# Attention block: operands through DRAM rows two heads ahead, and the fourth exp scaled in place for the transposes to add

**Trace summary.** How to read it: one execution, slowest core, us unless ns; L and a number is a source line. 1 busy time by engine, 2 the same in 40 slices (tenths; PEclk the granted TensorE clock), 3 DMA queues, 4 the chain that set the end, 5 groups by cost and what they waited for, 6 DMA issues and landing times.

```text
span 1634.7 us, 25054 instructions
## 1 busy us (share of the span) xinstructions
PE 1318.3 (81%) x7040; PEld 832.5 (51%) x7040; DVE 1181.2 (72%) x1831; ACT 983.0 (60%) x2612; POOL 763.7 (47%) x935
## 2 busy tenths in 40 slices
PE   4358887899779886898869997799877988789885
PEld 3125454556446554565535554465545655456563
DVE  1356796688768885787957887678876788678873
ACT  1156675666657665656647675566666666576670
POOL 0135445445535553553545464445544445364560
PEclk9569898999879987899988998899988999899997
DMA  4243334434244333433434442443334334344410
GB/s 134 54 104 87 72 87 97 94 71 114 47 104 94 89 96 77 92 81 75 101 78 91 94 101 64 104 94 76 98 70 94 83 89 104 64 92 94 110 34 16
DMA packets 101159, 139.74 MB, mean 85 GB/s; under 512 B 17160, under 2 KB 51080, under 8 KB 101008
## 3 DMA queue, kind: packets, MB, share of 16 engines
q1 hardware_dynamic: 100992, 137.90, 37.1%
q10 hardware_dynamic: 16, 0.02, 0.0%
HBM read 15.15 MB, written 4.21 MB: 12 GB/s over the span
## 4 chain that ended last, share of the span: by engine, by line
PE 39%; SPq 24%; DVE 18%; issue 10%; DMA 4%; ACT 4%; POOL 1%; DVEq 0%; ACTq 0%; POOLq 0%
PE aux L964 29%; PE scores L964 10%; SPq L415 6%; SPq L394 5%; DVE nmax L857 5%; SPq L395 5%; SPq L402 4%; DMA queries<-stage 4%; DVE probs L824 3%; ACT probs L648 2%; SPq L408 2%; DVE stats L735 1%; DVE xh L750 1%; DVE stage L897 1%; SPq L384 1%
## 5 line engine op out<-in xcount | busy, mean ns | idle before, releaser
L502 POOL TENSOR_SCALAR probs<-probs,coef 128x512 f32<-128x512 f32 x768 | 568.0, 761 | 545.5 <-DVE coef L819 545.5
L648 ACT ACTIVATE probs<-scores,nmax 128x512 f32<-128x512 f32 x1024 | 694.4, 693 | 176.5 <-DVE nmax L857 148.5
L857 DVE TENSOR_REDUCE nmax<-scores 128x2 f32<-128x1024 f32 x512 | 618.7, 1219 | 225.6 <-PE scores L964 217.9
L964 PE MATMUL scores<-keys,queries 128*128 128x512 f32 x1024 | 416.1, 494 | 133.6 <-DMA queries<-stage 98.7
L964 PE MATMUL aux<-ident,probs 128*128 128x128 f32 x3072 | 424.9, 293 | 25.9 <-DVE stage L897 10.0
L964 PEld LDWEIGHTS aux<-ident,probs 128*128 128x128 f32 x3072 | 377.6, 152 | 83.9 <-issue 41.3
L964 PEld LDWEIGHTS scores<-keys,queries 128*128 128x128 f32 x1024 | 177.7, 205 | 273.4 <-issue 202.8
L557 ACT ACTIVATE AT<-aux 128x512 f32<-128x512 f32 x256 | 154.2, 602 | 215.2 <-PE aux L964 213.7
L824 DVE SCALAR_TENSOR_TENSOR probs<-probs,coef 128x512 f32<-128x512 f32 x256 | 236.7, 925 | 5.8 <-POOL probs L502 5.8
L648 ACT ACTIVATION_READ_ACCUMULATOR probs<-scores,nmax 128x1 f32 x1024 | 215.9, 211 | 0.0
L516 POOL TENSOR_TENSOR q4m<-q,M 128x512 f32<-128x512 f32 x128 | 159.8, 1269 | 95.0 <-DMA M<-ohT 95.0
(11 more groups left out here) (125 smaller groups left out, 981.7 us busy)
## 6 DMA issues: line engine op xcount, KB each, us to landing
queries<-stage SPq DMA_DIRECT2D x512, 128.0 KB, 2.7
q<-qT SPq DMA_DIRECT2D x256, 64.0 KB, 2.2
M<-ohT SPq DMA_DIRECT2D x128, 128.0 KB
keys<-kT SPq DMA_DIRECT2D x128, 128.0 KB, 2.7
xn<-x SPq DMA_DIRECT2D x8, 512.0 KB, 4.6
rules<-ohT SPq DMA_DIRECT2D x256, 4.0 KB
xs<-x SPq DMA_DIRECT2D x8, 512.0 KB, 5.5
out<-xh SPq DMA_DIRECT2D x8, 512.0 KB, 3.6
```

Source lines behind the costliest of these rows:

```text
L502: last = nc.gpsimd.tensor_scalar(e, e, coef[:, h % 2, t, s:s + 1], 1.0, ALU.mult, ALU.mult)
L648: e = nc.scalar.activation(probs[:, w % 2, t, s, :], tile[:, n, :], ACT.Exp, bias=nmax[:, w % 2, t, s:s + 1], accum_out=den[:, w % 2, t, s ...
L857: nc.vector.tensor_reduce(nmax[:, w % 2, t, s0:s0 + 2], tile[:], X, ALU.max, negate=True).then_inc(nmax_ready, 1)
L964: return nc.tensor.matmul(out_, lhs, rhs, start=start, stop=stop, **kw)
```

**Old kernel.**

| | before |
|---|---|
| time, median of 3 runs (lowest to highest) | 1635.36 us (1630.25 to 1641.29) |
| the profiled execution's own time | 1636.58 us |
| span of the profile | 1634.7 us |
| TensorE busy (PE), share of the span | 1318.3 us, 81% |
| TensorE weight loads (PEld) | 832.5 us, 51% |
| VectorE (DVE) | 1181.2 us, 72% |
| ScalarE (ACT) | 983.0 us, 60% |
| GpSimd (POOL) | 763.7 us, 47% |
| mean granted TensorE clock | 0.904 of full speed |
| queue of SyncE (SPq): packets, moved, share of 16 engines' span | 100992, 137.90 MB, 37.1% |

**Task.**

```python
H, D, R, S, K = 8, 32, 6, 2, 2
q, k = heads(h @ Wq), heads(h @ Wk)
v = (h @ Wv).reshape(b, t, H, 2 * D)
scores = softmax(einsum('hbtd,dn->hbtn', q, Wgate))
w, idx = top_k(scores, K)                  # two of the four routed slots
full = onehot(idx + S, w / sum(w)); full[..., :S] = 1 / S
rw = full / sum(full); mask = rw != 0
qe = einsum('hbtd,hde->hbte', q, Wq_exp) * mask    # one per slot r
ke = einsum('hbtd,hde->hbte', k, Wk_exp) * mask
attn = softmax(einsum('rbqhd,rbkhd->rbhqk', qe, ke) / D ** 0.5)
o = einsum('rbhqk,rbkhd->rbqhd', attn, v * mask)
o = einsum('rbthd,rbth->bthd', o, rw) * silu(h @ Wg)
x = x + ga * (o @ Wo)
x = x + gb * ternary(norm(x)) @ (ternary(weight) + rram).T
```

**Patch.** q, the low and high parts of k, and the masks of a batch are stored to three DRAM tensors once a batch (at heads 6 and 7 of the batch before), and q4, masks, rules and keys are loaded from there: q4 by one transfer in the place of four, the rules by two in the place of four. Keys, queries and rules have four buffers in the place of two. The steps PREPARES prepare a head two heads before its scores, in the place of one: heads 2 to 7 in the first six heads, none in the seventh, the next batch's heads 0 and 1 in the eighth; the products "qx" move in BESIDE with them. VectorE multiplies the fourth exp by its coefficient in its place, in the same steps as it added it before, and waits for the coefficients and no longer for GpSimd; TensorE waits for both and transposes and adds all four.

```diff
+PREPARES = ((2,), (3,), (4,), (5,), (6,), (7,), (), (H, H + 1))
+DEPTH = 4
-SUMS = SLOTS - 1
+SCALED = SLOTS - 1
...
-    (0, 0): [("AT", 6, 0, -1)], (0, 2): [("qx", 1, 0), ("v", 0, 0)], (0, 3): [("AT", 6, 1, -1)],
+    (0, 0): [("AT", 6, 0, -1)], (0, 2): [("qx", 2, 0), ("v", 0, 0)], (0, 3): [("AT", 6, 1, -1)],
...
-    (7, 5): [("AT", 5, 3, 0)], (7, 7): [("PV", 2, 0)],
+    (7, 5): [("AT", 5, 3, 0), ("qx", 1, 1)], (7, 7): [("PV", 2, 0)],
...
-        keys = sb("keys", [P, 2, T], F32R)
-        queries = sb("queries", [P, 2, SLOTS, T], F32R)
+        keys = sb("keys", [P, DEPTH, T], F32R)
+        queries = sb("queries", [P, DEPTH, SLOTS, T], F32R)
-        rules = sb("rules", [P, 2, T], BF16)
+        rules = sb("rules", [P, DEPTH // 2, 2, T], BF16)
+
+        q_rows = nc.dram_tensor("q_rows", (NB, HID, T), F32, kind="Internal").ap()
+        k_rows = nc.dram_tensor("k_rows", (NB, HID, 2, T), F32, kind="Internal").ap()
+        mask_rows = nc.dram_tensor("mask_rows", (NB, 3 * H * NE, T), BF16, kind="Internal").ap()
...
-                                 ohT[row:row + NE, :].rearrange("e (o t) -> e o t", o=1).broadcast_to((NE, D, T))
-                                 ).then_inc(masks_loaded[h % 2], 16)
+                                 rows_in(mask_rows, b, 3 * NE * h + NE * n, NE).rearrange("b e (o t) -> (b e) o t", o=1)
+                                 .broadcast_to((NE, D, T))).then_inc(masks_loaded[h % 2], 16)
...
-                    sp.dma_start(rules[group, 0, :], ohT[row:row + NE, :]).then_inc(rules_loaded[h % 2], 16)
-                    sp.dma_start(rules[group, 1, :], ohT[first + 2 * NE:first + 3 * NE, :]
-                                 ).then_inc(rules_loaded[h % 2], 16)
+                    sp.dma_start(rules[rule_rows(h % 2, n), h % DEPTH // 2, :, :],
+                                 mask_rows[bass.ds(b, 1), 3 * NE * h:3 * NE * (h + 1)].rearrange(
+                                     "b (k e) t -> (b e) k t", e=NE)[:, n::2 - n, :]).then_inc(rules_loaded[h % DEPTH], 16)
...
-                for g in range(HG):
-                    sp.dma_start(q4[D * g:D * (g + 1), h % 2, :], qT[rows, h // HG, :]).then_inc(q4_loaded[h % 2], 16)
+                sp.dma_start(q4[:, h % 2, :], rows_in(q_rows, b, D * h, D).broadcast_to((HG, D, T))
+                             ).then_inc(q4_loaded[h % 2], 16)
...
-                                 kT[rows, h // HG, :, :].bitcast(F32)).then_inc(keys_loaded[h % 2], 16)
+                                 rows_in(k_rows, b, D * h, D).rearrange("b d p t -> (b d p) t")
+                                 ).then_inc(keys_loaded[h % DEPTH], 16)
...
+                    if w == H - 2 and after:
+
+                        taken(sp, i, kind, ("q", KC - 1, 1))
+                        store_rows(q_rows, i + 1, qT[:], q_stored)
+                        taken(sp, i, kind, ("oT", 1))
+                        sp.dma_start(mask_rows[bass.ds(i + 1, 1)].rearrange("b r t -> (b r) t"), ohT[:]
+                                     ).then_inc(masks_stored, 16)
+                        sp.wait_ge(q_stored, (i + 1) * 16 + 16)
...
+                    for rel, h in prepares(kind, w):
+                        scores_are_past(rel, h)
+                        load_rules(i + rel, h)
+                        load_keys(i + rel, h)
+                    if w < H - 1:
+                        for rel, h in prepares(kind, w + 1):
+                            load_for_masking(rel, h)
+                    for rel, h in prepares(kind, w):
                         taken(sp, i, kind, ("qx", h, rel))
                         load_queries(h)
...
-                def mix(h, t):
-
-                    acc = probs[:, h % 2, t, 0, :]
-                    return nc.vector.scalar_tensor_tensor(acc, probs[:, h % 2, t, SUMS, :],
-                                                          coef[:, h % 2, t, SUMS:SLOTS], acc, ALU.mult, ALU.add)
+                def scale_last(h, t):
+
+                    slot = probs[:, h % 2, t, SCALED, :]
+                    return nc.vector.tensor_scalar(slot, slot, coef[:, h % 2, t, SCALED:SLOTS], None, ALU.mult)
...
-                            dve.wait_ge(scaled, (i + rel) * (H * QT) + (h * QT + t + 1))
-                            mix(h, t).then_inc(mixed, 1)
+                            if t == 0:
+                                dve.wait_ge(coef_ready, (i + rel) * H + (h + 1))
+                            scale_last(h, t).then_inc(scaled_last, 1)
...
-                        pe.wait_ge(mixed, b * (H * QT) + (n * QT + t + 1))
+                        pe.wait_ge(scaled, b * (H * QT) + (n * QT + t + 1))
+                        pe.wait_ge(scaled_last, b * (H * QT) + (n * QT + t + 1))
                         for k in range(QT):
-                            for s in range(SUMS):
+                            for s in range(SLOTS):
                                 last = mm(ps[:, P * k:P * (k + 1)], probs[:, n % 2, t, s, P * k:P * (k + 1)],
-                                          ident[:], s == 0, s == SUMS - 1, is_transpose=True)
+                                          ident[:], s == 0, s == SLOTS - 1, is_transpose=True)
```

More of the change, by code:

```diff
@@ L65, in kind_at, with prepares @@
     return {-1: "pre", 0: "first", NB - 1: "last", NB: "tail"}.get(i, "mid")
+def prepares(kind, w):
+    scores, _, after = KINDS[kind]
+    return [divmod(n, H) for n in PREPARES[w % H] if (scores if n + H * (w // H) < H else after)]
 def mixing(w):
@@ L276, in build @@
         masks_loaded = [sem("masks_loaded_even"), sem("masks_loaded_odd")]
-        rules_loaded = [sem("rules_loaded_even"), sem("rules_loaded_odd")]
+        rules_loaded = [sem(f"rules_loaded{k}") for k in range(DEPTH)]
         q4_loaded = [sem("q4_loaded_even"), sem("q4_loaded_odd")]
-        keys_loaded = [sem("keys_loaded_even"), sem("keys_loaded_odd")]
-        queries_loaded = [sem("queries_loaded_even"), sem("queries_loaded_odd")]
+        keys_loaded = [sem(f"keys_loaded{k}") for k in range(DEPTH)]
+        queries_loaded = [sem(f"queries_loaded{k}") for k in range(DEPTH)]
+        q_stored = sem("q_stored")
+        k_stored = sem("k_stored")
+        masks_stored = sem("masks_stored")
         k_low = sem("k_low")
@@ L311, in build @@
         scaled = sem("scaled")
-        mixed = sem("mixed")
+        scaled_last = sem("scaled_last")
         xq_ready = sem("xq_ready")
@@ L316, in build @@
         pool_passed = sem("pool_passed")
+        sp_passed = sem("sp_passed")
         FIRST_DMAS, LATER_DMAS = 4, 5
-        MASKS, RULES, Q4, KEYS, QUERIES = 16 * S, 16 * 2 * S, 16 * HG, 16 * 2, 16 * 2 * SLOTS
+        MASKS, RULES, Q4, KEYS, QUERIES = 16 * S, 16 * S, 16, 16 * 2, 16 * 2 * SLOTS
         def rule_rows(a, n):
@@ L325, in build, with loads @@
         block = ctx.enter_context(nc.Block())
-        def loads(i, h, each):
-            return i * (each * H // 2) + each * (h // 2 + 1)
+        def loads(i, h, each, depth=2):
+            return i * (each * H // depth) + each * (h // depth + 1)
         def aux_is_full(eng, i, kind, item):
@@ L378, in load_gate, with rows_in, load_masks @@
                              ).then_inc(gate_loaded, 16)
-            def load_masks(h):
+            def rows_in(a, b, first, n, step=1):
+                return a[bass.ds(b, 1), first:first + n * step:step]
+            def load_masks(b, h):
                 for n in range(S):
-                    row = 3 * NE * h + NE * n
                     sp.dma_start(M[:, h % 2, n, :],
-                                 ohT[row:row + NE, :].rearrange("e (o t) -> e o t", o=1).broadcast_to((NE, D, T))
-                                 ).then_inc(masks_loaded[h % 2], 16)
@@ L388, in load_rules @@
-            def load_rules(h):
-                first = 3 * NE * h
+                                 rows_in(mask_rows, b, 3 * NE * h + NE * n, NE).rearrange("b e (o t) -> (b e) o t", o=1)
+                                 .broadcast_to((NE, D, T))).then_inc(masks_loaded[h % 2], 16)
+            def load_rules(b, h):
                 for n in range(S):
-                    row = first + NE * n
-                    group = rule_rows(h % 2, n)
-                    sp.dma_start(rules[group, 0, :], ohT[row:row + NE, :]).then_inc(rules_loaded[h % 2], 16)
-                    sp.dma_start(rules[group, 1, :], ohT[first + 2 * NE:first + 3 * NE, :]
-                                 ).then_inc(rules_loaded[h % 2], 16)
@@ L398, in load_q4 @@
-            def load_q4(h):
-                rows = slice(D * (h % HG), D * (h % HG + 1))
-                for g in range(HG):
-                    sp.dma_start(q4[D * g:D * (g + 1), h % 2, :], qT[rows, h // HG, :]).then_inc(q4_loaded[h % 2], 16)
-            def load_keys(h):
-                rows = slice(D * (h % HG), D * (h % HG + 1))
+                    sp.dma_start(rules[rule_rows(h % 2, n), h % DEPTH // 2, :, :],
+                                 mask_rows[bass.ds(b, 1), 3 * NE * h:3 * NE * (h + 1)].rearrange(
```

(104 more changed lines are left out.)

**Forecast.** Bound: the DMA queue in a batch's first three heads, then TensorE. 163 us of TensorE at 92% busy gives 177 us a batch, 1525 us over eight; kept boundary wait and low clock make it 1560 us, range 1510 to 1635.

**After the run.** Change in run time: +3.1%.

The kernel after takes 1689.12 us (median of 4 runs, 1683.73 to 1691.77) against 1637.13 us for the kernel before beside it: a ratio of 1.0313, 95% interval [1.0284, 1.0343]. It is slower by 3.1%, outside the range that was given.

A forecast was written before the change was run, and what follows sets the result against it.

The forecast's parts named there:

- the queue holds the first heads, and would leave the path: First three heads of a batch: SyncE's issues, 24% of the span, bound them; most of that share would go.
- each head is prepared two heads ahead, with some 20 us more for a landing: All heads: earlier preparation gives each landing some 20 us more before TensorE waits for it.
- a third of the wait at the batch boundary stays: Batch boundary: a third of the wait is kept, as two heads now load after the stores.
- a batch would fall to some 177 us: Whole batch: 163 us of TensorE at full clock, kept 92% busy, gives 177 us from 191.2, 14 less.
- the transposes cost 16 to 18 us a batch: TensorE: 128 more transposes a batch take 18 us, some 16 us at full clock.
- VectorE's part would halve: VectorE: 30.0 us a batch become a one-input scaling, perhaps half; little counts, as VectorE is not the bound.
- The rival named: First heads: queue never the real limit, transposes added in full, no gap closed, about 1730 us; slower given 0.14.

The follow-up runs named there:

- the rows alone: The kernel after with the fourth exp as before (VectorE adds it to the first, TensorE transposes three): 1643.54 us against 1634.64, ratio 1.0047.
- the fourth exp's change alone: The kernel before with only the fourth exp changed: VectorE scales it in place, TensorE transposes and adds four; 1648.56 us against 1634.64, ratio 1.0095.
- the last kernel: The kernel after with head 0's queries, then head 2's q4 and masks, issued ahead of the store of k's end: 1595.62 us against 1637.69.

**Why the prediction was wrong.**

The main cause: the change opened a new stall where one batch passes into the next. Take the stretch from head 7's "qx" product (from whose staged result a head's queries are loaded) to the next head 0's. It grew from 25.5 to 35.3 us a batch (means of six batches), and TensorE's idle time in it from 6.2 to 13.9, while the whole batch grew by 7.2, from 192.4 to 199.6. The change prepares two heads there in the place of one. SyncE issues in order: a store of k, the rules and keys of two heads, head 0's queries, head 1's, and only then the q and masks of head 2. Head 0's queries were issued 6.7 us after they were staged, as late as in the kernel before (6.8 us). But now ScalarE, in order too, stood 7.39 us with head 1's result, because there is one stage buffer and head 0's queries had not left it; TensorE stood 7.64 us behind ScalarE's exps, and 6.25 us more for head 2's masked queries, whose q and masks came last. With SyncE's order at that place alone changed, head 0's queries and head 2's q and masks ahead of the end of that store, the boundary took 24.7 us, with 3.9 of them idle on TensorE, and the kernel 1595.62 us in place of 1689.12, with all added transposes in it. That lies within the predicted range.

The Trainium skill's "DMA: Bandwidth & Descriptors", section "Anatomy of one DMA — SWDGE (gpsimd) path", says that a wait for a semaphore happens on the issuing sequencer before the transfer is sent. The trace shows the same on SyncE's queue: in the kernel after, SyncE waits 69.7 us in 8 waits for the store of k, and no later transfer of its queue is issued meanwhile.

- That the queue holds the first heads, and would leave the path: right behind the boundary. SyncE's share of the chain that ended last fell from 24% to 8%, and TensorE's wait for queries from 98.7 us in all to 9.3. With the rows alone, the stretches from head 0 to 1 and from 1 to 2 became 3.4 and 3.2 us shorter. At the boundary the wait passed to ScalarE, which waits 66.0 us in 8 waits for queries to leave the stage buffer.
- That each head is prepared two heads ahead, with some 20 us more for a landing: this does not hold for head 0 of a batch. By the diff it is prepared in head 7, one head before its scores, as it was; and the store of k and head 1's loads now share that one head.
- That a third of the wait at the batch boundary stays: the step that failed in direction. The stores and two heads' loads were named, and no order of SyncE's issues was followed through. It would have shown two "qx" products three steps apart on one stage buffer, with a landing between them, and head 2's q and masks behind all of it. TensorE's idle time there more than doubled, from 6.2 to 13.9 us. With the rows alone, and no transposes added, the boundary took 36.3 us and the kernel 1643.54 us, ratio 1.0047, so the rows gained nothing on balance.
- That a batch would fall to some 177 us, with TensorE's other work shrinking from 161.96 us to 147 at full clock, 16 us of transposes added, and TensorE busy for 92% of the time: the step that failed in size. In the batch of 200.4 us TensorE was busy for 173.3 us in place of 163; less the 11.2 us that the transposes took more, that is 162.1, no less than before. The mean granted clock rose only from 0.904 to 0.917; with the rows alone it was 0.891, with the fourth exp's change alone 0.931. The 92% came true outside the boundary (152.0 of 165.2 us) and failed in it (21.3 of 35.2 us). Against 177 us, 10.3 us of the difference are busy time and 13.1 idle time.
- That the transposes cost 16 to 18 us a batch: too much. They took 11.2 us more of TensorE's busy time. With them and VectorE's shorter part alone changed, a batch of the kernel before took 1.4 us more (1648.56 us, ratio 1.0095), because most of them fell into TensorE's idle time: 7.9 of its 31.0 us a batch were filled. With both halves, 2.8 us a batch of the loss are the idle time from head 0 to 2, which the rows had already taken.
- That VectorE's part would halve: it fell from 30.0 to 20.7 us a batch, 936 to 647 ns each. That little of it counts is not tested apart from the transposes.
- The rival named, that the queue was never the limit, did not come true either: with the rows alone the first heads did become shorter. The kernel became slower in another way.

What stays open: whether an order with head 0's keys further forward would gain more (in the last kernel TensorE still waits 38.9 us in 8 waits for key rows, which are issued behind head 2's masks), whether a second stage buffer would, and how much of the 2.5% gained there each half of the change is worth. None of these was tried.

**What to carry to other kernels.**

When loads are moved on an in-order queue, write down the queue's order over the one place where the stages meet, with each wait in it, and ask who stands behind it: here one reordering there was worth 93 us, more than the change's whole loss of 52. A transfer that comes late both before and after need not be the difference; look at what has been put behind it. When heads are prepared further ahead, check each one, the first of a batch above all, and each buffer on the way: four buffers of queries were filled through one stage buffer. Idle time of an engine behind a queue is not all gain: the next bound begins where that engine is full, and work added to it costs little only while the idle time is still there.

**What the runs showed of the hardware that was not expected.**

How long an issue held SyncE depended on what had been issued just ahead of it. One head's issues in the kernel before, and then in the kernel after (timeline of the queue):

```profile
844.70 3.15 SPq L402 DMA_DIRECT2D q<-qT  x4
847.97 1.25 SPq L384 DMA_DIRECT2D M<-ohT  x2
849.34 3.52 SPq L394 DMA_DIRECT2D rules<-ohT  x1
852.90 3.25 SPq L395 DMA_DIRECT2D rules<-ohT  x1
856.19 2.09 SPq L394 DMA_DIRECT2D rules<-ohT  x1
858.33 0.58 SPq L395 DMA_DIRECT2D rules<-ohT  x1
858.95 1.27 SPq L408 DMA_DIRECT2D keys<-kT  x2
860.35 5.05 SPq L415 DMA_DIRECT2D queries<-stage  x8
```

```profile
907.64 0.70 SPq L409 DMA_DIRECT2D rules<-mask_rows  x2
908.52 1.16 SPq L421 DMA_DIRECT2D keys<-k_rows  x2
909.93 0.58 SPq L415 DMA_DIRECT2D q<-q_rows  x1
910.77 1.31 SPq L402 DMA_DIRECT2D M<-mask_rows  x2
...
921.05 5.91 SPq L429 DMA_DIRECT2D queries<-stage  x8
```

Four rules of 4 KB out of SBUF held SyncE for 9.4 us; two of 8 KB out of DRAM take 0.70. A head's issues sum to 20.2 us before, nearly a whole head of 21.8, and to 9.7 after. But the rules are not slow by themselves. Elsewhere in the same batch of the kernel before:

```profile
814.24 10.17 SPq L402 DMA_DIRECT2D q<-qT  x4
...
981.91 0.64 SPq L394 DMA_DIRECT2D rules<-ohT  x1
...
983.85 0.58 SPq L395 DMA_DIRECT2D rules<-ohT  x1
```

In head 7 no masks are loaded ahead of the rules, and the same four take 2.4 us; where the four loads of q come right behind two loads of masks, at 814.24 us, it is they that take 10.17 us (2.49 us at 865.52 us, with no masks ahead). So in this kernel it is the four issues behind two loads of masks out of SBUF, whichever they are, that hold SyncE for 9.4 to 10.2 us. In the kernel after, the masks come out of DRAM, and the queries right behind them at 883.02 us take 5.87 us, in the range of the others (5.09 to 5.91). The change altered both the source and the order of these loads, and no run separates the two.

The shortest of VectorE's scalings in place take 0.47 to 0.48 us, the shortest of the scale and add before it 0.73 to 0.74. The Trainium skill's "VectorE: DVE Perf Modes", section "Mode 2×_2P — use both read ports for one tensor", says that an operation with one tensor, in SBUF, as its source can run at twice the rate even in 32 bits. The trace agrees in direction: the ratio here is 1.5 between the shortest, and 1.4 in the means of all 256 (925 to 654 ns); that this mode is the reason is not shown by a run.
